# The output stage of an image and text kernel: 23 groups of 384 tokens on 128 partitions in place of 26 groups of 336 on 112

### What does this kernel compute?

```python
out = fake_quant(out) @ fake_quant(w_proj) + b_proj      # projection, 192 -> 192
# in the kernel: h2 = h + out, then per token
# y  = (h2 - mean) * rstd                                # layer norm over 192
# h2 + gelu(y @ w1 + b1) @ w2 + b2                       # 192 -> 768 -> 192
```

### What does the change do?

The group becomes 384 tokens on 128 partitions. 8736 tokens are then 22.75 groups: 23 are run, and the last one is placed so that it ends with the last token and so computes 96 tokens of its neighbour again. Its store waits for the neighbour's. The number of groups becomes odd, so the unrolled end has five groups in place of four, and the loop eight rounds of two in place of ten.

```diff
-GROUP_TOKENS = 336
+GROUP_TOKENS = 384
 GP = GROUP_TOKENS // 3
-GROUPS = TOKENS // GROUP_TOKENS
+GROUPS = -(-TOKENS // GROUP_TOKENS)
...
     G = GROUP_TOKENS
+    END = GROUPS - 1
     FIRST, LAST = 1, (GROUPS - 4) // 2
...
+        def rows_of(m, size):
+
+            if isinstance(m, int) and m == GROUPS - 1:
+                return slice(TOKENS // (G // size) - size, TOKENS // (G // size))
+            return bass.ts(m, size)
...
-            for it in range(LAST, GROUPS // 2):
+            for it in range(LAST, END // 2 + 1):
                 for s in range(2):
-                    body(it, s)
+                    if it * 2 + s <= END:
+                        body(it, s)
...
-                    sp.dma_start(ot[:, q, 0, :], T["OT"][0:128, bass.ts(m, G)]).then_inc(ot_loaded[q], 16)
-                    sp.dma_start(ot[0:D2, q, 1, :], T["OT"][128:D, bass.ts(m, G)]).then_inc(ot_loaded[q], 16)
+                    sp.dma_start(ot[:, q, 0, :], T["OT"][0:128, rows_of(m, G)]).then_inc(ot_loaded[q], 16)
+                    sp.dma_start(ot[0:D2, q, 1, :], T["OT"][128:D, rows_of(m, G)]).then_inc(ot_loaded[q], 16)
                     sp.dma_start(hin[:, q, :, :].rearrange("p i d -> p (i d)"),
-                                 T["H"].rearrange("(r i) d -> r (i d)", i=3)[bass.ts(m, GP), :]).then_inc(hin_loaded[q], 16)
+                                 T["H"].rearrange("(r i) d -> r (i d)", i=3)[rows_of(m, GP), :]).then_inc(hin_loaded[q], 16)
...
                     sp.wait_ge(out_done, it * 2 + (s + 1))
-                    sp.dma_start(T["out"].rearrange("(r i) d -> r (i d)", i=3)[bass.ts(it * 2 + s, GP), :],
+                    if isinstance(it, int) and it * 2 + s == END:
+                        sp.wait_ge(stored[1 - s], 16 * ((END + 1) // 2))
+                    sp.dma_start(T["out"].rearrange("(r i) d -> r (i d)", i=3)[rows_of(it * 2 + s, GP), :],
                                  out[:, s, :, :].rearrange("p i d -> p (i d)")).then_inc(stored[s], 16)
...
                 for s in range(2):
-                    sp.wait_ge(stored[s], 8 * GROUPS)
+                    sp.wait_ge(stored[s], 16 * ((GROUPS - s + 1) // 2))
...
                 for f in (4, 5):
-                    fc2(GROUPS // 2 - 1, 1, f)
+                    fc2(END // 2, END % 2, f)
...
-                split(GROUPS // 2 - 1, 1, 5)
-                finish(GROUPS // 2 - 1, 1)
+                split(END // 2, END % 2, 5)
+                finish(END // 2, END % 2)
```

### What did one profiled run look like?

How to read it: one execution, slowest core, us unless ns; L and a number is a source line. 1 busy time by engine, 2 the same in 40 slices (tenths; PEclk the granted TensorE clock), 3 DMA queues, 4 the chain that set the end, 5 groups by cost and what they waited for, 6 DMA issues and landing times. The chain is left out here.

```text
span 1844.1 us, 35921 instructions
## 1 busy us (share of the span) xinstructions
PE 1400.7 (76%) x10631; PEld 1047.7 (57%) x10631; DVE 1427.6 (77%) x3041; ACT 1264.1 (69%) x3048; POOL 471.2 (26%) x1051
## 2 busy tenths in 40 slices
PE   6999489999997377954444444449999949999977
PEld 5999378888886255721111111125555538888867
DVE  4788557776676487989999999989999947887861
ACT  1776344444443386979999999959999936777752
POOL 6211211111110000223333333326666700010100
PEclk9999789999999688975555555559999969999998
DMA  8877100000000033731011111013333362222210
GB/s 184 242 232 243 45 1 7 11 10 10 10 11 11 20 104 101 261 132 37 27 37 37 34 30 37 27 54 102 100 100 101 89 216 69 67 84 67 69 39 4
DMA packets 88777, 141.13 MB, mean 77 GB/s; under 512 B 12968, under 2 KB 70267, under 8 KB 88577
## 3 DMA queue, kind: packets, MB, share of 16 engines
q1 hardware_dynamic: 84545, 128.36, 24.1%
q0 software_dynamic: 3552, 11.53, 1.9%
q10 hardware_dynamic: 608, 0.31, 0.1%
HBM read 94.36 MB, written 45.80 MB: 76 GB/s over the span
## 5 line engine op out<-in xcount | busy, mean ns | idle before, releaser
L1513 PE MATMUL rw_ps<-rw_qk 32*128 32x273 bf16 x768 | 138.1, 404 | 222.5 <-DVE rw_sums L1545 139.1
L1579 ACT ACTIVATE rw_ps<-rw_ps,rw_nb 128x273 f32<-128x273 f32 x608 | 290.5, 523 | 15.6 <-POOL rw_nb L1480 14.3
L1538 DVE TENSOR_REDUCE rw_nm<-rw_ps 128x2 f32<-128x546 f32 x448 | 292.4, 698 | 11.0 <-PE rw_ps L1513 11.0
L1870 ACT ACTIVATE pr_e<-pr_ps 128x819 f32<-128x819 f32 x288 | 234.0, 854 | 31.1 <-PE pr_ps L1814 22.5
L1513 PEld LDWEIGHTS rw_ps<-rw_qk 32*128 32x128 bf16 x768 | 39.6, 99 | 320.7 <-DVE rw_sums L1545 154.2
L1946 DVE TENSOR_SCALAR pr_p<-pr_e 128x822 bf16<-128x822 f32 x288 | 178.2, 665 | 22.3 <-ACT pr_e L1870 12.8
L1579 ACT ACTIVATION_READ_ACCUMULATOR rw_ps<-rw_ps,rw_nb 128x1 f32 x608 | 163.7, 269 | 0.0
L1814 PE MATMUL pr_ps<-pr_q,raw_tiles 128*128 128x273 bf16 x864 | 151.4, 285 | 12.0 <-DMA pr_q<-kept_QK 11.5
L1480 POOL TENSOR_TENSOR rw_nb<-rw_nm,c_sc 128x2 f32<-128x2 f32 x448 | 86.1, 194 | 268.5 <-DVE rw_nm L1538 268.5
L377 PE MATMUL im_psx<-im_weff,im_xt 120*128 120x193 f32 x784 | 136.9, 334 | 0.7 <-DVE im_bias L400 0.7
L377 PEld LDWEIGHTS im_psx<-im_weff,im_xt 120*128 120x128 f32 x784 | 131.5, 194 | 1.0 <-DVE im_bias L400 1.0
(11 more groups left out here) (407 smaller groups left out, 3579.4 us busy)
## 6 DMA issues: line engine op xcount, KB each, us to landing
im_xt<-in_xcol SPq DMA_DIRECT2D x49, 480.0 KB, 5.7
kept_QK<-qk_qko SPq DMA_DIRECT2D x64, 205.5 KB, 2.0
rw_qk<-kept_QK SPq DMA_DIRECT2D x32, 411.0 KB
raw_tiles<-kept_QK SPq DMA_DIRECT2D x128, 51.4 KB, 1.8
pr_q<-kept_QK SPq DMA_DIRECT2D x32, 205.5 KB, 2.6
qz_yt<-kept_Y SPq DMA_DIRECT2D x32, 204.8 KB
out_hin<-kept_H SPq DMA_DIRECT2D x26, 252.0 KB, 3.2
out<-out_out SPq DMA_DIRECT2D x26, 252.0 KB, 3.1
```

The lines of the kernel that those rows point to most:

```text
L1513: ins = pe.matmul(ps[:, bank + c, 0:N], qk[r, s, 0, g, t * 128:(t + 1) * 128], qk[r, s, 1, g, 0:N], start=True, stop=True)
L1538: v.tensor_reduce(nm[:, s, columns(pair)], ps[:, bank:bank + w, 0:N], AX.X, ALU.max, negate=True).then_inc(maxed, 1)
L1579: ins = act.activation(scores, scores, ACT.Exp, bias=nb[:, s, i:i + 1], scale=alpha, accum_out=zz[s][:, i:i + 1])
L1870: act.activation(e[:, w % 3, :, 0:N], ps[:, 3 * at:3 * at + 3, 0:N], ACT.Exp, scale=alpha).then_inc(exp_done[at], 1)
```

### How long did it take before?

| | before |
|---|---|
| time, median of 3 runs | 1846.61 us |
| profiled execution | 1845.87 us, span 1844.1 us |
| mean granted TensorE clock | 0.839 of full |
| TensorE busy | 1400.7 us, 76% |
| VectorE busy | 1427.6 us, 77% |
| ScalarE busy | 1264.1 us, 69% |
| output stage, first load issue to the last store issued | 1485.6 to about 1789 us |

### What happened to the run time?

Faster: a run takes 1.0% less time than it did.

The changed kernel takes 1827.35 us (median of four runs, 1824.51 to 1828.72), the one before 1846.59 us in the same comparison: a ratio of 0.9896, 95% interval 0.9878 to 0.9913, so 19.2 us less. The forecast was 1831.0 us, with a range of 1827.0 to 1836.5.

What follows compares the result with a forecast made beforehand. TensorE was taken to bound the output stage; 269.6 us there would become 253.3, less some half a microsecond given back at first and last groups: 1846.6 - 15.6 = 1831.0 us, range 1827.0 to 1836.5.

Steps and rivals of the forecast that it cites:

- What doesn't grow: Output stage on TensorE: fc2 (54 matmuls, 4.45 us), projection and bias rows take the same for 128 tokens as 112.
- the growth of a group: Output stage on TensorE: fc1 up 0.62 us, transposes about 0.1, so a group goes from 10.64 to 11.36 us.
- The start and the end: Output stage: the start gains little; the longer first and last groups give back some half a microsecond.
- The sum: Output stage after its start: 25.3 groups of 10.64 us (269.6) become 22.3 of 11.36 (253.3), about 16 us less.
- The way to the other side: Output stage: larger GELU, split and transpose hand-overs idle TensorE 1 us more per group; kernel 1853 us; chance of slower 0.03.

### Why was the prediction right, and where it was off?

- **The cause.** The kernel is faster because the output stage runs 23 groups where it ran 26, and a group of 384 tokens, 14% more, takes only 5.6% longer, because about half of its time on TensorE (fc2, the projection and the bias rows) doesn't grow with the tokens. Between the third group and the last there were 23 periods of 10.56 us and are now 20 of 11.15: 19.8 us in the traces, and the medians differ by 19.2. Size and number were also told apart: 26 groups of 384 tokens, overlapping, took 1859.78 us against 1843.75 for the kernel before, 16.0 us more (13.6 in the periods of the traces), and three periods of 11.15 us less are 33.5.
- **What doesn't grow.** The forecast said that fc2, where the tokens are the stationary operand, would take the same time for 128 as for 112. It does: 17 matmuls start in 1.41 us after and 1.40 before, with the means at 247 and 248 ns. It also said that ScalarE's GELU would grow by about 0.05 us and not take over; it went from 533 to 573 ns, and ScalarE is busy 37.1 of 50 us.
- **The strongest rival to this cause** is that a full-width stationary operand matters, since its load took 98 ns and that of 112 columns 131; the forecast didn't name it. It falls. With 23 groups of 381 tokens the operands were 127 wide, their load took 137 ns, and with the load of h and the store of the output in two parts of 112 and 15 rows the kernel took 1827.32 us, like the change. (With 127 rows in one transfer it took 2118.51 us, of which the split took away all 291; that loss was the transfers'.)
- **The step that was mis-sized** is the growth of a group. The forecast added 0.62 us for fc1 and 0.1 for the transposes to a period of 10.64, and so came to 11.36; the period is 11.15, from 10.56. Three parts of it:
  - fc1 grew by 0.54 with its waits, not 0.62. Five matmuls went from 0.72 to 0.81 us; scaling the whole 0.72 by 384 / 336 also scaled a part that isn't per column. Two starts differ by 0.082 us at 192 columns and 0.162 at 384, so the slope is 0.417 ns a column, and 48 columns x 30 matmuls are 0.60; the 0.06 between that and 0.54 is then what waits inside fc1 gave back, an estimate that no row shows by itself. The Trainium skill, TensorE: Matmul & The Clock Gate, in "Back-to-back issue gap", gives N / 2.4 + 2.5 ns as the gap of a single matmul; that is 82.5 and 162.5, and the trace agrees. For a stream of weight loads and matmuls, which this is, it says that the formula counts too much at large N, and gives about 131 ns at 512 columns; the 162 ns measured at 384 are already more, and the measurement decides.
  - the transposes grew by 0.03, not 0.1.
  - two hand-overs, which the sum put at nothing, moved against each other. Before fc1 TensorE waits for the group's low fp16 parts, which four instructions on ScalarE and VectorE make; each handles 48 more columns, and together they grew by 0.18 us, as did the projection with this wait (0.68 to 0.86). The wait for the next group's normalised `y` fell by 0.15, for the instructions that make it didn't grow (376 ns each in both) while fc1 did. The two nearly cancel, which is luck and not a step of the forecast.
- **The waits are not a footnote.** The forecast let only TensorE's stream grow. With fc1 cut to 336 columns and all else at 384 (it leaves out a part of the tokens' result) the period in the loop fell only from 11.18 to 10.94 us, though fc1 fell by 0.50, because TensorE waited for `y` in all 23 groups instead of 2; the kernel before waited in 22 of 26.
- **The start and the end** were to give back half a microsecond; they gave back none. The third group's normalisation comes 44.8 us after the stage's first ScalarE instruction before and 44.6 after, and what follows the last one takes 71.6 and 71.7 us. The 44.6 us came out again with 26 groups of 384 tokens.
- **The sum.** The forecast took off three groups of 10.64 us and let 22.3 grow by 0.72, which by itself is 15.9 us; the traces have three of 10.56 less and 20 grown by 0.59, 19.8 us. Of the difference the smaller growth of a group is 2.6 us and the fewer groups that grow 1.7, less 0.2 for the shorter period. The half microsecond for the start and the end does the rest. (The forecast's own terms, 269.6 less 253.3 less half a microsecond, make 15.8 and not 15.6.)
- **The way to the other side** named in the forecast, hand-overs that leave TensorE idle for a further 1 us a group, was the right kind of wait and the wrong size: one grew by 0.18 us, the other shrank by 0.15.

### What carries over to other kernels?

Where tokens are the stationary operand of one product and the stream of the next, only the second grows with the group, so a wider group, up to the 128 partitions, does the first for fewer groups; count which matmuls have a stream that doesn't depend on it. A period on a busy engine is its stream plus the waits of the hand-overs, and a longer stream can cover one of them: here 0.50 us more of fc1 cost the period only 0.24. Judge a group size by its transfers first: 112 and 128 partitions were fine in one transfer, while 122 and 127 turned this gain into a loss until the rows went out as 112 and a rest.
